# Thirty batch turns of a two-layer graph kernel: the rolled loop over batches written out as straight code with constant waits

## The chip, the cores and the metric

One core of one Trainium2 chip runs the whole program. The metric is the device time of one execution in microseconds (us); lower is better. The engines are TensorE (PE, with its weight loads shown as PEld), VectorE (DVE), ScalarE (ACT), GpSimd (POOL) and SyncE (SP), which here issues all data transfers. A "q" behind an engine's name in a row (PEldq, DVEq, SPq) marks an instruction of that engine's sequencer.

## What is computed

The input x has 32 batches of 256 x 512 float32. Cut to what matters:

```python
h = relu(layernorm(x))                                # over the last axis
q, k = wq @ h, wk @ h                                 # per batch, 512 each
att = softmax(leaky_relu(q[None, :] + k[:, None]))    # 512 x 512
x = x + relu(adj @ (h @ att.T) + bm)                  # layer 0
h = relu(layernorm(x))                                # 256 x 512
z_l, z_g = h @ W_lang.T, h @ W_grav.T
K_l = rows_to_one(relu(cosines(z_l)) * not_eye * adj)
K_g = rows_to_one(exp(-dist2(z_g) / (2 * sigma**2)) * not_eye * adj)
x = x + ((w * K_l + (1 - w) * K_g) @ (h @ W_V.T)) @ W_O.T   # layer 1
```

## The kernel before, in words

**Work.** Each float32 matrix is split into a high and a low part, and each product is three matmuls (lines 319 to 321, 342 to 344). What doesn't depend on the batch (the products of the weights) is made in a prologue. Then each of the 32 batches needs the same work, and the kernel runs it as a software pipeline: one call of `turn(b, ...)` on each engine works on four neighbouring batches at once. On PE, turn b makes the two projections of batch b (`project`, L366), the weighted sum of layer 0 of batch b+1 (`weighted`, L334), the Gram matrix of batch b, the transposes of batch b+1, adjacency times h of batch b+2 (`adj_h`, L324), and the last product of batch b-1 (`mix`, L413); it ends with `transpose_h2` (L356, its transposes are line 362) and `values` (L395, which starts behind them). The transposes on line 362 come eight to a turn, and the first of the eight is used below as the mark at which one turn is cut from the next.

**Order.** Every engine's order is written out by hand, and the engines meet only through semaphores. All buffers are single or take turns by parity (`b.p`) and by batch modulo four (`b.x`, the four tiles `xt`). A wait compares a semaphore with a count that grows with the batch number.

**The loop.** B is 32, so `ROUNDS` (L210) is 7. Every engine runs turn 0 as straight code, then seven rounds of a hardware loop (`Fori`, L290 on SP, L306 on the other four) with four turns in its body, in which the counts of the waits are worked out in registers from the loop variable; turns 29 and 30 and the last turn are straight code again. Turns 1 to 28 are thus the loop's. Six times the loop jumps back, behind turns 4, 8, 12, 16, 20 and 24; the seventh time it goes on to turn 29.

**The small chain through memory.** Layer 0 needs the row of k values on all partitions. In turn b, DVE finishes them for batch b+2 in `top_q` (L823); SP writes them out (`write_k`, L231, the transfer k_scratch<-qk, L233) and reads them back to all partitions (`read_k`, L235, k_rows<-k_scratch, L237), with the norms' own pair in between and behind (L242, L246) and then a store of 512 KB and a load of 512 KB (L250, L229). In the next turn DVE takes the maximum (`max_of_q`, L827), clamps (L833), ACT makes exponentials (L560, L566), DVE makes the weights `pw` (L840), ACT their high part (L572) and DVE their low part `pw_lo` (`low_p`, L843, by way of L780); PE's `weighted` waits for these at L338 and starts at L342.

Of the kernel before, what the change touches and what calls it, by code (L numbers as in the profile page):

```python
# [32 lines left out]
Batch = namedtuple("Batch", "n p x round")  # L33

def after(b, k):
    return Batch(b.n + k, (b.p + k) % 2, (b.x + k) % 4, b.round + (b.x + k) // 4)

def graph_layers_kernel(nc, x, adj, adj_wq_wk, bm, wl, wg, wv, wo_t, gate_logit, log_sigma, out):  # L40
# [6 lines left out]
    B, C, N = x.shape  # L47
# [15 lines left out]
    with ctx:  # L63
# [143 lines left out]
        wl_in = [s.wl_in0, s.wl_in1, s.wl_in2, s.wl_in3]  # L207

        block = ctx.enter_context(nc.Block())
        ROUNDS = (B - 4) // 4  # L210

        def batch(n):
            return Batch(n, n % 2, n % 4, n // 4)
# [12 lines left out]
        @block.sync  # L226
        def _(sp):
            def load_x(b):
                sp.dma_start(xt[b.x][:, :, :], x_v[b.n]).then_inc(x_in[b.x], 16)  # L229

            def write_k(c):  # L231
                sp.wait_ge(s.q_top_done, c.n + 1)
                sp.dma_start(k_scratch[:, :], qk[:, FT:2 * FT + 1]).then_inc(s.k_out, 16)  # L233

            def read_k(c):  # L235
                sp.wait_ge(s.k_out, 16 * (c.n + 1))
                sp.dma_start(k_rows[:, :, :].rearrange("q p s -> q (p s)"),  # L237
                             k_scratch.rearrange("p s -> (p s)").partition_broadcast(P)).then_inc(s.k_in, 16)

            def write_norms(e):  # L240
                sp.wait_ge(s.norms_done, (RT + 1) * (e.n + 1))
                sp.dma_start(norm_scratch[:, :], norms[:, :, :].rearrange("p s r -> p (s r)")).then_inc(s.norm_out, 16)  # L242

            def read_norms(e):
                sp.wait_ge(s.norm_out, 16 * (e.n + 1))
                sp.dma_start(norm_rows, norm_scratch.rearrange("p s -> (p s)").partition_broadcast(P)).then_inc(s.norm_in, 16)  # L246

            def store(b):
                sp.wait_ge(s.added, RT * (b.n + 1))
                sp.dma_start(out_v[b.n], result[:, :, :]).then_inc(s.stored, 16)  # L250

            for k in range(FT):
                sp.dma_start(stage_a[:, k, :], wl[k * P:(k + 1) * P, :]).then_inc(wl_in[k], 16)
            load_x(FIRST)
            sp.dma_start(wcat[:, :, :], adj_wq_wk.rearrange("(r p) o -> p r o", p=P)).then_inc(s.weights_in, 16)
            sp.dma_start(bm_col[:, :], bm.rearrange("(r p) -> p r", p=P),
                         allow_slow_non_contiguous=True).then_inc(s.small_in, 16)
            sp.dma_start(stage_b[:, :, :], wg.rearrange("(t p) d -> p t d", p=P)).then_inc(s.wg_in, 16)
            sp.dma_start(gate_in[:, 0:1], gate_logit.partition_broadcast(P)).then_inc(s.small_in, 16)
            sp.dma_start(gate_in[:, 1:2], log_sigma.partition_broadcast(P)).then_inc(s.small_in, 16)  # L260
            for i, stage in enumerate(wv_stage):
                sp.dma_start(stage[:, :, :],
                             wv.rearrange("(t p) d -> p t d", p=P)[:, 2 * i:2 * i + 2, :]).then_inc(s.wvo_in, 16)
            for k, stage in enumerate(wo_stage):
                sp.dma_start(stage, wo_t[k * P:(k + 1) * P, :]).then_inc(s.wvo_in, 16)
            load_x(batch(1))
            sp.dma_start(adj_off[:, :, :], adj.rearrange("(r p) m -> p r m", p=P)).then_inc(s.adj_in, 16)
            load_x(batch(2))

            def turn(b, norm0, load, finish):  # L270
                a, e = after(b, 2), after(b, -1)
                if norm0:
                    write_k(a)
                write_norms(b)
                if norm0:
                    read_k(a)
                read_norms(b)
                if finish:
                    store(e)
                    if load:  # L280
                        load_x(after(e, 4))

            write_k(FIRST)
            read_k(FIRST)
            sp.wait_ge(s.wv_lo_done, FT)
            load_x(batch(3))
            write_k(batch(1))
            read_k(batch(1))
            turn(FIRST, True, False, False)
            with sp.Fori(0, ROUNDS) as i:  # L290
                for k in range(1, 5):
                    turn(Batch(4 * i + k, k % 2, k % 4, i + k // 4), True, True, True)
            for n in range(4 * ROUNDS + 1, B - 1):
                turn(batch(n), n + 2 < B, False, True)
            write_norms(batch(B - 1))
            read_norms(batch(B - 1))
            store(batch(B - 2))
            for r in range(RT):
                sp.wait_ge(s.added, RT * (B - 1) + r + 1)
                sp.dma_start(out_v[B - 1][:, r, :], result[:, r, :]).then_inc(s.stored, 16)  # L300
            sp.wait_ge(s.stored, 1 + 16 * (B - 1 + RT))

        def run_batches(eng, turn, last_turn):

            turn(batch(0), True, False)
            with eng.Fori(0, ROUNDS) as i:  # L306
                for k in range(1, 5):
                    turn(Batch(4 * i + k, k % 2, k % 4, i + k // 4), True, True)
            for n in range(4 * ROUNDS + 1, B - 1):
                turn(batch(n), n + 2 < B, True)  # L310
            last_turn(batch(B - 1), batch(B - 2))

        @block.tensor
        def _(pe):
# [194 lines left out]
            def last_turn(b, e):  # L509
# [25 lines left out]
                mix(b, 1)  # L535

            run_batches(pe, turn, last_turn)

        @block.scalar  # L540
        def _(act):
# [166 lines left out]
            def last_turn(b, e):  # L708
# [14 lines left out]
                high_kt(b)  # L723

            run_batches(act, turn, last_turn)

        @block.gpsimd
        def _(pool):
# [39 lines left out]
            def last_turn(b, e):  # L769
                power(rnorm, sq_guard[:, :], s.guard_done, b.n + 1, s.norms_done)  # L770

            run_batches(pool, turn, last_turn)

# [408 lines left out]
```

## Time and profile before

| what | value |
|---|---|
| median of 3 runs | 1138.14 us (1137.07 to 1139.42) |
| the profiled execution's own time | 1142.49 us |
| its span, first to last instruction | 1140.5 us |
| mean granted TensorE clock | 0.991 of full speed |
| busy: PE, PEld, DVE, ACT, POOL | 1091.7, 985.9, 908.1, 608.5, 75.2 us |
| packets on the instruction queues | 75 (1.23 MB) on queue 8, 46 (0.38 MB) on queue 14 |

The profiled execution took 4.35 us longer than the median of the runs. Busy shares are means over the span. Because matmuls overlap each other and their ends are modelled, a turn's cost is better read from its length, mark to mark, than from PE's busy time. "Issue" as the cause of idle time means that the engine waited for nothing that the profile shows.

### The profile page before, as it was taken

To read this page: it belongs to the slowest core of one execution; us is meant where nothing else is said; L and a number is where in the kernel's file an instruction comes from. 1 tells how busy PE (TensorE), PEld (TensorE's weight loads), DVE (VectorE), ACT (ScalarE), POOL (GpSimd) and SP (SyncE) were. 2 spreads that over 40 slices of the span, in tenths; PEclk is the share of its full clock that TensorE was granted. 3 is DMA by queue.
4 is the path that set the end of the run, shared out by engine and by line. 5 is a ranking of instruction groups with operands and counts; after the bars stand their busy time and mean duration, and the time that the engine had idled before them with its cause. 6 is when DMAs were issued, how large, how long until landed. Compare 5 with 4: busy or idle time off the path is not lost.

```text
span 1140.5 us, 20574 instructions
## 1 busy us (share of the span) xinstructions
PE 1091.7 (96%) x7152; PEld 985.9 (86%) x7152; DVE 908.1 (80%) x2700; ACT 608.5 (53%) x1150; POOL 75.2 (7%) x139
## 2 busy tenths in 40 slices
PE   8889999999998999999999999989999899999995
PEld 5788998889998999989998899979999899988974
DVE  4667888798887889878878888878887788897854
ACT  3555556466554556555555555555555555565531
POOL 0000000000000000000000000000000000000000
PEclk9899999999999999999999999999999999999998
DMA  6000221101212210222110121121011222102111
GB/s 232 20 12 22 59 59 59 57 6 59 58 59 61 59 26 34 58 61 59 59 59 17 46 59 58 59 61 44 24 50 59 61 59 59 34 27 58 40 29 46
DMA packets 39305, 58.92 MB, mean 52 GB/s; under 512 B 12048, under 2 KB 12560, under 8 KB 39184
## 3 DMA queue, kind: packets, MB, share of 16 engines
q1 hardware_dynamic: 39184, 57.31, 17.1%
q8 instruction: 75, 1.23, 0.5%
q14 instruction: 46, 0.38, 0.2%
HBM read 40.37 MB, written 16.92 MB: 50 GB/s over the span
## 4 chain that ended last, share of the span: by engine, by line
PE 75%; DVE 9%; DMA 6%; ACT 5%; issue 3%; POOL 0%; SPq 0%; DVEq 0%; ACTq 0%; POOLq 0%
PE bank L319 18%; PE bank L321 18%; PE bank L320 18%; PE bank L342 5%; PE bank L343 5%; PE bank L344 5%; DMA k_rows<-k_scratch 3%; DMA k_scratch<-qk 2%; PE bank L352 2%; PE bank L362 2%; PE bank L391 2%; PE bank L409 1%; ACT pw_hi L572 1%; ACT t_hi L587 1%; DVE gt_lo L820 1%
## 5 line engine op out<-in xcount | busy, mean ns | idle before, releaser
L342 PE MATMUL bank<-gt_hi,pw_hi 128*128 128x258 f32 x512 | 145.9, 285 | 7.6 <-DVE pw_lo L780 7.6
L343 PE MATMUL bank<-gt_lo,pw_hi 128*128 128x258 f32 x512 | 145.2, 284 | 0.0
L344 PE MATMUL bank<-gt_hi,pw_lo 128*128 128x258 f32 x512 | 145.1, 283 | 0.0
L780 DVE TENSOR_TENSOR t_lo<-bank,t_hi 128x512 fp32r<-128x512 f32 x128 | 88.1, 690 | 34.4 <-ACT t_hi L587 33.4
L587 ACT CAST v_hi<-bank 128x512 fp32r<-128x512 f32 x64 | 37.6, 587 | 143.8 <-PE bank L321 143.8
L576 ACT ACTIVATE yt<-bank,rinv_col 128x256 f32<-128x256 f32 x128 | 53.6, 472 | 109.1 <-DVE rinv_col L849 109.1
L342 PEld LDWEIGHTS bank<-gt_hi,pw_hi 128*128 128x128 f32 x512 | 97.6, 191 | 9.4 <-issue 3.5
L319 PE MATMUL bank<-t_hi,h2t_hi 128*128 128x512 f32 x256 | 103.2, 403 | 2.2 <-DVE t_lo L780 2.2
L319 PE MATMUL bank<-m_hi,h2t_hi 128*128 128x512 f32 x256 | 103.5, 404 | 0.0
L545 ACT ACTIVATE h<-xt,shift,rstd 128x512 f32<-128x512 f32 x128 | 97.2, 810 | 10.8 <-DVE shift L810 9.6
L321 PE MATMUL bank<-m_hi,h2t_lo 128*128 128x512 f32 x256 | 101.1, 395 | 0.0
L320 PE MATMUL bank<-m_lo,h2t_hi 128*128 128x512 f32 x256 | 101.0, 394 | 0.0
L321 PE MATMUL bank<-t_hi,h2t_lo 128*128 128x512 f32 x256 | 100.9, 394 | 0.0
L320 PE MATMUL bank<-t_lo,h2t_hi 128*128 128x512 f32 x256 | 100.6, 393 | 0.0
L319 PE MATMUL bank<-h2t_hi,ul_hi 128*128 128x256 f32 x320 | 90.7, 283 | 9.3 <-issue 7.5
L319 PE MATMUL bank<-h2t_hi,ug_hi 128*128 128x256 f32 x320 | 90.2, 282 | 8.1 <-issue 8.1
L343 PEld LDWEIGHTS bank<-gt_lo,pw_hi 128*128 128x128 f32 x512 | 97.5, 190 | 0.0
L344 PEld LDWEIGHTS bank<-gt_hi,pw_lo 128*128 128x128 f32 x512 | 97.2, 190 | 0.0
L572 ACT CAST pw_hi<-pw 128x512 fp32r<-128x512 f32 x128 | 73.2, 620 | 39.3 <-DVE pw L840 39.3
L732 POOL TENSOR_TENSOR rstd<-var_eps,minus_half 128x2 f32<-128x2 f32 x64 | 44.1, 689 | 719.2 <-DVE var_eps L793 719.2
L321 PE MATMUL bank<-h2t_hi,ul_lo 128*128 128x256 f32 x320 | 90.2, 282 | 0.0
L321 PE MATMUL bank<-h2t_hi,ug_lo 128*128 128x256 f32 x320 | 90.1, 282 | 0.0
(146 smaller groups left out, 3067.8 us busy)
## 6 DMA issues: line engine op xcount, KB each, us to landing
xt<-in_x SPq DMA_DIRECT2D x32, 512.0 KB, 6.4
out_x<-result SPq DMA_DIRECT2D x31, 512.0 KB, 5.1
k_rows<-k_scratch SPq DMA_DIRECT2D x32, 320.0 KB, 3.8
stage_b<-norm_scratch SPq DMA_DIRECT2D x32, 256.0 KB, 4.5
stage_a<-in_wl SPq DMA_DIRECT2D x4, 256.0 KB, 3.8
stage_b<-in_wg SPq DMA_DIRECT2D x1, 1024.0 KB, 8.7
xt<-in_wv SPq DMA_DIRECT2D x1, 512.0 KB, 7.7
result<-in_wv SPq DMA_DIRECT2D x1, 512.0 KB, 7.9
```

Source lines behind the costliest of these rows:

```text
L319: nc.tensor.matmul(dst, lh, rh, start=(starts and n == 0), stop=False)
L320: nc.tensor.matmul(dst, lh, rl, start=False, stop=False)
L321: last = nc.tensor.matmul(dst, ll, rh, start=False, stop=(ends and n == len(pairs) - 1))
L342: nc.tensor.matmul(dst, pw_hi[:, j, ms], gt_hi[:, j, :], start=(j == 0), stop=False)
L343: nc.tensor.matmul(dst, pw_hi[:, j, ms], gt_lo[:, j, :], start=False, stop=False)
L344: last = nc.tensor.matmul(dst, pw_lo[:, j, ms], gt_hi[:, j, :], start=False, stop=(j == FT - 1))
L545: nc.scalar.activation(done[0][:, r, :], src[:, r, :], ACT.Relu, bias=shift[:, which, r:r + 1], scale=rstd[:, which, r:r + 1]).then_inc(do ...
L572: nc.scalar.copy(pw_hi[:, j, :], pw[:, j, :]).then_inc(s.pw_hi_done, 1)
L576: nc.scalar.activation(yt[:, m, :], bank[YT_BANK[m]][:, 0:C], ACT.Copy, scale=rinv_col[:, m:m + 1]).then_inc(s.yt_scaled, 1)
L587: nc.scalar.copy(dst, src).then_inc(done, 1)
L732: nc.gpsimd.tensor_tensor(dst, src, minus_half[:, :], ALU.pow).then_inc(done, 1)
L780: nc.vector.tensor_tensor(dst, src, f(hi), ALU.subtract).then_inc(done, 1)
```

## The change

On all five engines the loop is replaced by a Python loop that emits turns 1 to 30 one after the other, each with its batch number as a constant. The calls, their order, their flags (a load of x in turns 1 to 28, work on batch b+2 in turns 1 to 29), the buffers and the semaphores are the same. The waits compare with constants.

```diff
-        ROUNDS = (B - 4) // 4
...
             turn(FIRST, True, False, False)
-            with sp.Fori(0, ROUNDS) as i:
-                for k in range(1, 5):
-                    turn(Batch(4 * i + k, k % 2, k % 4, i + k // 4), True, True, True)
-            for n in range(4 * ROUNDS + 1, B - 1):
-                turn(batch(n), n + 2 < B, False, True)
+            for n in range(1, B - 1):
+                turn(batch(n), n + 2 < B, n + 3 < B, True)
...
             turn(batch(0), True, False)
-            with eng.Fori(0, ROUNDS) as i:
-                for k in range(1, 5):
-                    turn(Batch(4 * i + k, k % 2, k % 4, i + k // 4), True, True)
-            for n in range(4 * ROUNDS + 1, B - 1):
+            for n in range(1, B - 1):
                 turn(batch(n), n + 2 < B, True)
             last_turn(batch(B - 1), batch(B - 2))
```

## Rows read from the trace of the kernel before

**Rows 1.** The page: each engine's busy time, and the chain that ended last by engine.

```profile
PE 1091.7 (96%) x7152; PEld 985.9 (86%) x7152; DVE 908.1 (80%) x2700; ACT 608.5 (53%) x1150; POOL 75.2 (7%) x139
...
PE 75%; DVE 9%; DMA 6%; ACT 5%; issue 3%; POOL 0%; SPq 0%; DVEq 0%; ACTq 0%; POOLq 0%
```

**Rows 2.** Windows, mark to mark: ordinary turns within the loop's body.

```profile
core 0: us, PE busy (x) PEld busy (x) DVE busy (x) ACT busy (x) POOL busy (x), PEclk, DMA share, GB/s
119.57:152.21 32.64, 32.64 (x222) 29.97 (x220) 27.94 (x86) 18.48 (x35) 2.27 (x4) 1.00 0.21 52
...
420.39:453.03 32.64, 32.64 (x222) 29.97 (x221) 27.90 (x84) 18.48 (x35) 2.26 (x4) 1.00 0.19 51
```

**Rows 3.** Windows: the six turns with a jump back, then turns 5 to 28 together.

```profile
217.82:253.16 35.34, 33.28 (x221) 29.92 (x221) 27.68 (x84) 18.70 (x35) 2.26 (x4) 1.00 0.17 50
351.64:387.75 36.11, 33.16 (x222) 30.00 (x222) 28.38 (x88) 18.89 (x35) 2.27 (x4) 1.00 0.17 49
485.67:521.13 35.46, 33.01 (x221) 30.02 (x220) 27.59 (x83) 18.68 (x35) 2.27 (x4) 1.00 0.17 50
619.88:655.33 35.45, 33.17 (x222) 30.02 (x222) 28.26 (x88) 18.70 (x35) 2.27 (x4) 1.00 0.17 50
753.64:789.89 36.25, 33.10 (x221) 30.00 (x221) 28.33 (x88) 18.99 (x35) 2.27 (x4) 1.00 0.17 48
888.29:924.31 36.02, 33.09 (x222) 29.98 (x222) 28.34 (x88) 18.88 (x35) 2.27 (x4) 1.00 0.17 49
...
217.82:1023.51 805.69, 787.81 (x5282) 719.34 (x5281) 668.16 (x1993) 446.73 (x840) 54.38 (x96) 1.00 0.18 51
```

**Rows 4.** Windows: a fourth turn of the body, and turn 29, straight code.

```profile
184.85:217.82 32.97, 32.92 (x221) 29.98 (x220) 27.29 (x82) 18.70 (x35) 2.27 (x4) 1.00 0.14 51
...
1023.51:1057.82 34.31, 33.21 (x221) 30.14 (x221) 27.80 (x84) 18.67 (x35) 2.27 (x4) 1.00 0.18 49
```

**Rows 5.** Sequencer instructions of lines 306 and 290: ns min/median/max, first and last start.

```profile
L306 PEldq COMPARE_BRANCH  x7: 83/4766/5135, 220.6 to 1026.3; - x7
...
L306 ACTq COMPARE_BRANCH  x7: 40/45/45, 221.7 to 1027.5; - x7
...
L306 DVEq COMPARE_BRANCH  x7: 60/68/68, 222.4 to 1028.1; - x7
...
L290 SPq COMPARE_BRANCH  x7: 40/45/50, 225.2 to 1029.6; - x7
```

**Rows 6.** Waits over the whole run: us in total, times, longest us.

```profile
PE bank L319 <- issue: 15.6, 12, 1.9
...
PE bank L342 <- DVE pw_lo L780: 7.6, 9, 3.1
...
DVE q_max L829 <- issue: 12.3, 3, 4.2
```

**Rows 7.** Instruction queues: whole run; one round, turns 5 to 8; three turns, 10 to 12.

```profile
q8 instruction: 75, 1.23, 0.5%
q14 instruction: 46, 0.38, 0.2%
...
q8 instruction: 10, 0.16, 0.5%
q14 instruction: 6, 0.05, 0.2%
...
q8 instruction: 5, 0.08, 0.4%
q14 instruction: 2, 0.02, 0.1%
```

**Rows 8.** Timeline, turn 5's start: DVE's maximum behind the jump back.

```profile
227.21 0.39 DVE L829 TENSOR_REDUCE q_max<-k_rows 128x1 f32<-128x128 f32 x1 [4.22 <-issue]
```

**Rows 9.** The k write: its landing in an ordinary turn, and behind turns 7 and 27.

```profile
L233 SPq DMA_DIRECT2D k_scratch<-qk x1: 319/319/319, 119.5 to 119.5; - x1
...
DMA to landing us min/median/max: 1.4/1.4/1.4
...
L233 SPq DMA_DIRECT2D k_scratch<-qk x1: 332/332/332, 318.5 to 318.5; - x1
...
DMA to landing us min/median/max: 3.2/3.2/3.2
...
L233 SPq DMA_DIRECT2D k_scratch<-qk x1: 332/332/332, 989.5 to 989.5; - x1
...
DMA to landing us min/median/max: 4.1/4.1/4.1
```

**Rows 10.** Timeline: the weighted sum's first matmul in turns 8, 28 and 29.

```profile
332.49 0.36 PE L342 MATMUL bank<-gt_hi,pw_hi 128*128 128x258 f32 x1 [0.16 <-DVE pw_lo L780]
...
1004.36 0.36 PE L342 MATMUL bank<-gt_hi,pw_hi 128*128 128x258 f32 x1 [1.04 <-DVE pw_lo L780]
...
1038.59 0.36 PE L342 MATMUL bank<-gt_hi,pw_hi 128*128 128x258 f32 x1 [1.10 <-DVE pw_lo L780]
```

**Rows 11.** DMA issues on the page: KB each, median us from issue to landing.

```profile
out_x<-result SPq DMA_DIRECT2D x31, 512.0 KB, 5.1
k_rows<-k_scratch SPq DMA_DIRECT2D x32, 320.0 KB, 3.8
```

## The prediction

> **What bounds the kernel now.** I read the page first [rows 1]: PE is busy for 1091.7 of 1140.5 us and holds 75% of the chain that ended last, so the end moves only with PE. "Issue" holds another 3% of that chain. Next come the windows from mark to mark. Turns inside the loop's body repeat at exactly 32.64 us, at a granted clock of 1.00, and PE is busy for all of it [rows 2]. That is the floor of a turn. The turns that begin with a jump back are the long ones: 35.34, 36.11, 35.46, 35.45, 36.25 and 36.02 us [rows 3]. The third view is the waits [rows 6]: PE sat idle for 15.6 us on "issue" in 12 stretches at line 319, which is two for each of six jumps. The fourth is the loop's own line [rows 5]. PE's branch takes 83 ns where it falls through and 4766 ns at the median where it jumps. It is issued while some microseconds of matmuls are still queued, and these hide part of it. The branches of the other engines take 40 to 68 ns, but DVE's first work behind the one of turn 5 starts 4.22 us late for no wait that the profile shows [rows 8], and three such stretches make 12.3 us [rows 6]. So a jump is slow because the target's code is not there, and the instruction queues say the same: one round of four turns takes 10 packets on queue 8, while three of its turns without the jump take 5 [rows 7].
>
> **The change, part by part.** (1) The six jumps go on PE. The six turns add up to 214.63 us [rows 3], and six at the floor [rows 2] would be 195.84, so 18.79 us lie on the path. This price is taken from turn lengths and so holds everything that happens in them, PE's two idle stretches and whatever DVE's late start adds; the two are not added to each other. (2) The jumps go on DVE, ACT, POOL and SP too. That is inside the 18.79. Once PE's stall is gone, what is late next is the low part of the weights, and in turns 2 and 11 it is on time [rows 2]. (3) The register work for the counts and the seventh, fallen-through branch (83 ns) go. I cost them at nothing: they run on sequencers beside the array, and PE is busy for 32.64 of 32.64 us with them in place [rows 2]. If that cover were thinner than it looks, taking them away could only help. (4) More code is fetched once instead of fewer addresses over again. On PE this is no more traffic. The body is streamed in every round already, 5 packets in three turns, and the whole run has 75 on queue 8 [rows 7]; without some 3 extra at each jump, 57 are left. They carry 14304 matmuls and weight loads [rows 1] and the waits, so about 260 instructions each (an estimate), 1.8 packets a turn before and after. I take nothing for the streaming itself. The three turns from 387.75 to 485.67 us lasted 97.92, which is three times 32.64, with five of these packets arriving in them.
>
> (5) The packets fall elsewhere, and this is the one term that can have either sign. The k write usually lands 1.4 us after its issue, but 3.2 and 4.1 us behind turns 7 and 27 [rows 9]. In the turn that uses it the weighted sum then starts late, by an idle of 0.16 to 1.04 us, and 1.10 in turn 29 [rows 10]. I read this as an instruction packet in the same DMA engines' way: it happens in every fourth turn, where the loop's fixed layout puts the packet at the same place. All turns but the six of the jumps exceed the floor by this: 805.69 less 24 times 32.64 less 18.79 is 3.54 us in turns 5 to 28 [rows 3], and turns 4 and 29 add 0.33 and 1.67 [rows 4]. That is 5.54 us, nearly all of it in eight turns, or 0.7 us a hit. In straight code the packets come every 18 us (32.64 by 1.8) and drift through the turn. The chain is exposed from the k write's issue to the landing of the read, 1.4 and 3.8 us [rows 9, 11], some 5.3 with the gap between. A packet falls there in 5.3/18, or 0.29, of the turns: 8.5 of 29, by 0.7 us, is 6.0 us. The term is thus 0.4 us of loss. Its bounds are no hit at all, 5.5 us of gain, and 1.67 us [rows 4] in 8.5 turns, 14.2 us, which is 8.7 us of loss. I take the middle one since the same sizes of transfers and packets meet.
>
> **The sum.** 18.8 less 0.4 is 18.4 us. The profiled execution would go from 1142.49 to 1124.1 us, its span from 1140.5 to 1122.1. That execution stood 4.35 us above the median of the runs, and I carry this over: 1138.14 less 18.4 is 1119.7, and I give 1119.5.
>
> [...] The branch that jumps on PE has a median record of 4766 ns, and the ones that fall through or belong to other engines 40 to 83 ns [rows 5]. [...]
>
> **Rivals.**
> - *The late k chain stays in the six turns.* PE's idle stretches may hide that the weights would have been late anyway. For it: DVE started 4.22 us late in turn 5 [rows 8], PE waited for the low part of the weights in 9 places for 7.6 us [rows 6], and turn 29, straight code with no jump before it, still took 34.31 us [rows 4]. Against it: turns 2 and 11, also without a jump before them, are at the floor. If each of the six keeps between 0.7 and 1.67 us [rows 4], 4.2 to 10.0 us come off the gain: 1124 to 1130, say 1126. Chance 0.11.
> - *Code that fitted is now fetched and waited for: slower.* A round's instructions on ACT, SP and POOL are few (35 and 4 a turn on ACT and POOL [rows 2]). Their packets of 8 KB (0.38 MB by 46 [rows 7]) hold half of PE's 260, some 130 instructions. Straight code makes ACT cross into a new packet about 8 times in 28 turns, and SP and POOL together some 5 times. If each of 13 crossings cost what a jump costs now, 18.79/6 or 3.13 us, that would be 40.7 us of loss against 18.8 of gain: 1160. It decides from 1.45 us a crossing. Against it: DVE has 84 instructions a turn [rows 2], crosses such a boundary about every one and a half turns already, and keeps the floor. Chance 0.06.
> - *The stall isn't the jump's*: the turns stay long for a reason that comes back every fourth turn, such as the buffers' turn by four, and only the branch records go. 1138. Against it: the two idle stretches begin within 5 us of the branch and nowhere else. That the diff leaves a loop on some engine is not to be seen in it: both places where loops stand are replaced. Chance 0.04.
> - *The packets hardly meet the k chain any more*: 18.8 plus up to 5.5 gives 1114. Chance 0.03.
>
> **How the numbers follow.** The forecast has 0.76, and by its own bounds runs from 1115 to 1124 or so. The range 1115.5 to 1126.5 takes in these and the better part of the first rival; the slower case, no change, and the far gain are left out. Faster by over 0.2% (2.3 us, about what a measurement of this kernel can tell from no change): 0.76 + 0.11 + 0.03 = 0.90. Within it: 0.04. Slower: 0.06.
>
> **What would show it right or wrong.** Right: no branch record of microseconds on PE, no idle on "issue" at line 319 in the turns, no 4 us of it before DVE's maximum, some 57 packets on queue 8 instead of 75, turns at 32.64 us with about eight or nine of them longer by 0.3 to 1.7, and in these a k write or read that lands late and PE waiting for the low part of the weights. Wrong on the first step: turns 5, 9, 13 and so on still above 35 us. Wrong on the fourth: idle on "issue" at places that come back at the spacing of the packets. Wrong on the fifth: turns off the floor in more than 12 places or by over 1.7 us, or a waiting time for the weights above 10 us.

## The result, and the profile after

The changed kernel took 1125.23 us at the median of four executions (1123.14 to 1127.79), against 1138.78 for the kernel before beside it: a ratio of 0.9881, 95% interval 0.985 to 0.9912, or 13.6 us less. Measured twice more beside the kernel before, on chips 7 and 0, it gave 1119.45 against 1136.29 (0.9856, 0.9841 to 0.987) and 1125.41 against 1138.40 (0.9889, 0.9864 to 0.9914). The gain is thus 13 to 17 us where 18.6 was forecast. The profiled execution took 1123.14 us, 19.35 less than the profiled one of before.

The page, as in [rows 1, 7]: the chain by engine, and the packets of the two instruction queues.

```profile
PE 1087.6 (97%) x7152; PEld 985.7 (88%) x7152; DVE 907.4 (81%) x2700; ACT 607.2 (54%) x1150; POOL 75.2 (7%) x139
...
q8 instruction: 58, 0.95, 0.3%
q14 instruction: 35, 0.29, 0.1%
...
PE 77%; DVE 10%; ACT 6%; DMA 5%; issue 1%; POOL 0%; SPq 0%; DVEq 0%; POOLq 0%
```

"Issue" fell from 3% of the chain to 1%, and queue 8 from 75 packets to 58. The windows, with the columns of [rows 2]: turn 2, then turns 5, 9, 13, 17, 21 and 25, which had the jumps, then 10 and 28, the longest now, and turns 5 to 28 together.

```profile
119.95:152.59 32.64, 32.64 (x222) 29.97 (x220) 27.89 (x86) 18.46 (x35) 2.27 (x4) 1.00 0.21 52
218.14:250.81 32.67, 32.67 (x221) 29.90 (x221) 27.72 (x84) 18.67 (x35) 2.26 (x4) 1.00 0.21 52
349.40:383.03 33.63, 32.87 (x222) 29.93 (x221) 27.67 (x84) 18.67 (x35) 2.26 (x4) 1.00 0.20 50
482.37:515.01 32.64, 32.64 (x222) 29.87 (x220) 27.27 (x82) 18.69 (x35) 2.27 (x4) 1.00 0.21 51
613.09:645.73 32.64, 32.64 (x222) 29.97 (x221) 27.90 (x86) 18.48 (x35) 2.27 (x4) 1.00 0.18 51
743.65:776.29 32.64, 32.64 (x221) 29.96 (x220) 28.30 (x88) 18.47 (x35) 2.26 (x4) 1.00 0.20 52
875.28:907.92 32.64, 32.64 (x221) 29.97 (x220) 27.93 (x86) 18.46 (x35) 2.27 (x4) 1.00 0.21 52
383.03:416.95 33.92, 32.95 (x221) 30.00 (x221) 27.78 (x84) 18.66 (x35) 2.27 (x4) 1.00 0.17 50
973.67:1007.81 34.14, 33.05 (x221) 30.07 (x221) 27.81 (x84) 18.66 (x35) 2.27 (x4) 1.00 0.16 50
218.14:1007.81 789.67, 785.79 (x5281) 719.48 (x5281) 667.66 (x1993) 445.72 (x840) 54.37 (x96) 1.00 0.19 51
```

The floor is unchanged. The six turns that made 214.63 us [rows 3] now make 196.86, and turns 5 to 28 fell from 805.69 to 789.67. The waits of PE, against [rows 6], have no "issue" on a matmul any more; the wait for the low weights stays:

```profile
PE bank L335 <- DVE pw_lo L773: 6.8, 7, 2.9
```

VectorE's maximum in turn 5 starts 0.02 us behind the landing of the k rows, where it had stood idle on "issue" for 4.22 us [rows 8]. Those 4.22 us are not all VectorE's stall. In turn 5 of the kernel before the k rows were read late too, at 221.5 us, and landed 4.2 us on:

```profile
L237 SPq DMA_DIRECT2D k_rows<-k_scratch x1: 320/320/320, 221.5 to 221.5; - x1
...
DMA to landing us min/median/max: 4.2/4.2/4.2
```

The maximum at 227.21 us thus came 1.6 us behind the landing, and over the six turns with a jump 0.6 to 1.6 us. The rest of the idle time was a wait for the k rows that the view puts down to "issue". In turn 28 the write of k still lands late, 4.0 us after its issue, and the weighted sum with it, as in [rows 9, 10]. These are VectorE's timeline in turn 5, the k write behind turn 27 (its lines of the tile's view), and TensorE's timeline in turn 28:

```profile
224.88 0.39 DVE L822 TENSOR_REDUCE q_max<-k_rows 128x1 f32<-128x128 f32 x1 [1.55 <-DMA k_rows<-k_scratch]
...
L232 SPq DMA_DIRECT2D k_scratch<-qk x1: 332/332/332, 974.1 to 974.1; - x1
...
DMA to landing us min/median/max: 4.0/4.0/4.0
...
988.61 0.36 PE L335 MATMUL bank<-gt_hi,pw_hi 128*128 128x258 f32 x1 [1.09 <-DVE pw_lo L773]
```

### The profile page after: what moved, and what is told of

Its sections match the earlier page's. It is cut to its first block, busy times and chain, and to the rows that moved or that the text cites. A ratio compares the mean times of both kernels' runs of the same rounds, so it can differ in the third digit from the quotient of the medians.

```text
span 1121.4 us, 19305 instructions
## 1 busy us (share of the span) xinstructions
PE 1087.6 (97%) x7152; PEld 985.7 (88%) x7152; DVE 907.4 (81%) x2700; ACT 607.2 (54%) x1150; POOL 75.2 (7%) x139
## 4 chain that ended last, share of the span: by engine, by line
PE 77%; DVE 10%; ACT 6%; DMA 5%; issue 1%; POOL 0%; SPq 0%; DVEq 0%; POOLq 0%
PE bank L312 19%; PE bank L314 19%; PE bank L313 18%; PE bank L335 5%; PE bank L336 5%; PE bank L337 5%; DMA k_rows<-k_scratch 3%; PE bank L345 2%; PE bank L355 2%; PE bank L384 2%; DMA k_scratch<-qk 1%; DVE stats L778 1%; ACT pw_hi L565 1%; PE bank L402 1%; ACT t_hi L580 1%
## 5 line engine op out<-in xcount | busy, mean ns | idle before, releaser
L313 PE MATMUL bank<-h2t_lo,ul_hi 128*128 128x256 f32 x320 | 90.6, 283 | 0.0
```

What stands on the lines that cost most here:

```text
L313: nc.tensor.matmul(dst, lh, rl, start=False, stop=False)
```

## The experiments

The theory: a taken jump waits for the target's code, on TensorE and on VectorE at once, and this costs a turn some 3 us. Rivals: one engine's stall only covers lateness that would stay; the long turns come from something with a period of four; the small engines pay as well. Twelve runs followed: ten other kernels, and the changed kernel twice more. Each ratio is to the kernel before, measured beside it on the same chip. Straight code ran beside the kernels with a part of the loop left, the one with two jumps, and the one with both k slots in one tensor; the kernels with the hint, with two scratch tensors, with the early k and with the moved head have only the kernel before beside them.

### The change again

> The changed kernel once more, beside the kernel before on the same chip, for a firmer ratio and a second profile. Theory A (the jumps of the loop cost 3.1 us each, the drifting instruction packets give back less than 1 us in all): 17 to 19 us below the kernel before in every comparison. Rival R (the drift costs several us in many executions and little in the one that was profiled): 12 to 14 us below, and a profile in which the turns exceed 32.64 us by 10 us or more in all, instead of the 6.7 us of the first profile.

1119.45 us against 1136.29, 16.8 less. All turns from 2 to 29 together stood 4.2 us above the floor in this profile, so the drift costs as little as in the first profile and the rival R falls on that side; yet the gain is between the two forecasts. Its own turn 1 was 1.5 us longer, because the granted clock stood at 0.50 for 3.4 us of it (0.95 on the mean of the turn). These are the turn, and 3.2 us within it:

```profile
85.49:119.82 34.33, 34.33 (x220) 31.17 (x221) 25.94 (x77) 18.49 (x35) 2.01 (x4) 0.95 0.08 18
...
86.60:89.80 3.20, 3.20 (x9) 2.43 (x9) 1.29 (x2) 0.63 (x2) 0.00 (x0) 0.50 0.64 125
```

### TensorE alone in the loop

```diff
+            if eng is nc.tensor:        # e1; in e2 "is not nc.tensor", SP's loop kept too
+                turn(batch(0), True, False)
+                with eng.Fori(0, ROUNDS) as i:
...
+                return
             turn(batch(0), True, False)
             for n in range(1, B - 1):
```

> TensorE alone keeps the loop, the other four engines are straight code. Theory A (TensorE's own two idle stretches behind each jump make the price, 15.6 us of idle time in the trace of before): 12 to 18 us slower than the changed kernel, with a branch record of 4 to 5 us and the idle time on issue at the first projections back, and VectorE's maximum directly behind the landing of the k rows. Rival B (the late start of VectorE makes the price, and TensorE's idle time only hides it): at most 5 us slower.

1134.53 us, 15.1 above the change (ratio 0.9982, 0.9969 to 0.9994). Its windows of turns 5 and 9, and who waited for whom:

```profile
217.38:252.22 34.84, 33.14 (x221) 30.00 (x221) 28.31 (x88) 18.88 (x35) 2.27 (x4) 1.00 0.16 50
350.60:386.06 35.46, 33.13 (x221) 29.99 (x221) 28.32 (x88) 19.01 (x35) 2.28 (x4) 1.00 0.15 49
...
PE bank L322 <- issue: 13.3, 12, 2.2
```

The 12 idle stretches are back, 13.3 us in all, and no stretch on "issue" is listed for VectorE's maximum. TensorE's stall alone makes nearly the whole price. Turn 17 of this profile took 37.57 us, and it held 3.4 us at a granted clock of 0.50:

```profile
618.89:656.46 37.57, 34.54 (x221) 31.42 (x220) 28.38 (x88) 19.14 (x35) 2.27 (x4) 0.95 0.17 46
```

### TensorE straight, the other four in the loop; and VectorE alone

> TensorE is straight code, the other four engines keep the loop. If the stalls on TensorE and on VectorE lie beside each other and each alone would make the turn long: the maximum of VectorE starts 8.7 to 9.4 us behind the mark as before, the weighted sum then at 15.4 to 16.1 instead of 13.57, so 2 to 2.5 us for each of six turns and 11 to 15 us more than the changed kernel. If TensorE's stall alone is the price (theory A in its narrow form): within 3 us of the changed kernel.

1137.64 us, 18.2 above the change and a little above the kernel before (1.0018, 1.0005 to 1.0031). The windows of turns 5 and 9, then VectorE's and TensorE's timelines in turn 5:

```profile
217.54:252.48 34.94, 33.19 (x222) 30.07 (x221) 27.76 (x84) 18.69 (x35) 2.27 (x4) 1.00 0.16 49
350.40:385.79 35.39, 33.23 (x221) 30.08 (x220) 27.57 (x84) 18.67 (x35) 2.27 (x4) 1.00 0.15 48
...
226.52 0.39 DVE L835 TENSOR_REDUCE q_max<-k_rows 128x1 f32<-128x128 f32 x1 [3.78 <-issue]
...
233.28 0.36 PE L348 MATMUL bank<-gt_hi,pw_hi 128*128 128x258 f32 x1 [1.09 <-DVE pw_lo L786]
```

TensorE has no jump, but VectorE was idle for 3.78 us before its maximum, which started 1.7 us behind the landing of the k rows (1.7 to 3.4 us in the six turns), and the weighted sum, 6.8 us behind it, waits. To see whether VectorE is enough, it alone got the loop (the same edit with `nc.vector`):

> VectorE alone keeps the loop. If the late maximum of VectorE behind a jump is what made TensorE-straight, others-rolled slow: six turns at 35 to 36 us again, 14 to 18 us slower than straight code, idle time on issue before the maximum in each of the six. If it took another engine's loop as well (ScalarE or SyncE late): at most 8 us slower.

1142.66 us, 17.3 above straight code beside it (1.004, 1.0021 to 1.0059). VectorE's wait in this kernel, and its turn 5:

```profile
DVE q_max L832 <- issue: 30.5, 6, 6.0
...
217.67:253.18 35.51, 33.25 (x222) 30.11 (x221) 27.74 (x84) 18.67 (x35) 2.26 (x4) 1.00 0.15 48
```

All six jumps show now, with 5.1 us of idle time each, of which 2.0 to 4.3 us lie behind the landing of the k rows. So the two stalls run side by side, and either one alone costs 15 to 18 us: writing out one of the two engines would have brought 2 us or nothing.

### The three small engines in the loop

The same edit with `eng is nc.scalar or eng is nc.gpsimd`, and SyncE's loop kept.

> TensorE and VectorE straight; ScalarE, GpSimd and SyncE keep the loop, in which they never stalled in the trace of before (branches of 45 ns). If only the two engines with long bodies pay for a jump: as straight code within 1.5 us, with fewer packets on queue 14 (about 27 instead of 35) and perhaps 1 us less for the meetings that these made in turns 7, 10 and 20. If the small bodies pay too (an issue of SyncE or a first instruction of ScalarE that starts late behind the jump): 3 us or more above straight code, in the turns behind a jump.

1124.53 us, against 1125.41 for straight code beside it: no difference. Queue 14 carried 27 packets instead of 35, so the code of these three loops was not fetched again in every round; with VectorE alone in the loop the queue carried 54. Turn 10 was at the floor (32.64 us), turns 7 and 20 were not (33.06 and 33.22). The last rival falls.

### Two jumps instead of six

```diff
-        ROUNDS = (B - 4) // 4
+        ROUNDS = (B - 4) // 8
...
-                for k in range(1, 5):
+                for k in range(1, 9):
```

> Loops of three rounds with eight turns in the body on all engines: two jumps instead of six, the other turns straight. Theory A (a fixed price of 3.1 us a jump): 6.3 us slower than the changed kernel, a third of the way back. Rival C (the turns are long because of something that returns every fourth turn, not because of the jump): as slow as the kernel before.

1125.95 us, 6.5 above the change (0.9914, 0.99 to 0.9927). Windows of turns 9 and 17, behind the two jumps, and of turn 13:

```profile
348.85:385.21 36.36, 34.45 (x221) 31.42 (x220) 28.15 (x88) 18.89 (x35) 2.26 (x4) 0.95 0.18 48
614.59:650.23 35.64, 33.38 (x221) 29.90 (x220) 27.19 (x82) 18.66 (x35) 2.27 (x4) 1.00 0.16 49
...
483.13:516.66 33.53, 33.02 (x221) 30.05 (x220) 27.68 (x84) 18.66 (x35) 2.26 (x4) 1.00 0.14 50
```

The two turns with a jump cost 3.7 and 3.0 us. Turn 9 held 3.4 us at a granted clock of 0.50 (0.95 on the mean), which is about 1.7 of its 3.7 us (an estimate: half of 3.4). Turns 5, 13 and 21 stand 0.9 to 1.0 us above the floor and turn 25 at it. A cause with a period of four turns is excluded as the source of the 3 us.

### The loop with a branch hint

```diff
-            with eng.Fori(0, ROUNDS) as i:
+            with nc.Fori(0, ROUNDS, engines=OrderedEngineSet([eng.engine]), hint_back_edge=True) as i:
```

```profile
L307 PEldq BRANCH_PREFETCH_HINT  x7: 36/36/45, 87.8 to 885.2; - x7
```

1131.07 us against 1139.59, 8.5 less (0.9919, 0.9898 to 0.994), where 13 to 17 were expected. The branch of the loop's line on TensorE (columns as in [rows 5]), two of TensorE's and VectorE's waits, and the windows of turns 5 and 13:

```profile
L307 PEldq COMPARE_BRANCH  x7: 88/1123/1682, 219.4 to 1017.1; - x7
...
DVE q_max L830 <- DMA k_rows<-k_scratch: 49.4, 31, 3.3
PE bank L343 <- DVE pw_lo L781: 15.4, 16, 3.3
...
216.63:250.38 33.75, 32.94 (x222) 30.00 (x221) 27.73 (x84) 18.68 (x35) 2.27 (x4) 1.00 0.17 51
...
482.00:516.47 34.47, 33.20 (x222) 29.99 (x221) 27.70 (x84) 18.67 (x35) 2.27 (x4) 1.00 0.16 50
```

The branch fell from 4766 to 1123 ns, no idle matmul is left on "issue", and VectorE's maximum starts right behind the landing of the k rows in all six turns. I read this as the fetch having been most of the branch's price; what the trace shows is that 3.6 us of the record went with the hint. But the six turns still exceed the floor by 9.0 us together: their packets (70 on queue 8) fall on the k write and read behind the mark, and PE now waits for the weights 16 times. This is the prediction's first rival, alive under the jumps and priced by it between 0.7 and 1.67 us a turn; it measures 1.5. In straight code these packets are gone with the jumps (58 on queue 8).

### What is left: the k chain

The k write of a batch taken out of the way of its read, by reading the values of the batch before; the attention of layer 0 is thereby left without its own k values:

```diff
-                sp.dma_start(k_scratch[:, :], qk[:, FT:2 * FT + 1]).then_inc(s.k_out, 16)
+                sp.dma_start(k_scratch[c.p][:, :], qk[:, FT:2 * FT + 1]).then_inc(s.k_out, 16)
...
-                sp.wait_ge(s.k_out, 16 * (c.n + 1))
+                sp.wait_ge(s.q_top_done, c.n + 1)
+                sp.wait_ge(s.k_out, 16 * max(c.n, 1))
...
-                             k_scratch.rearrange("p s -> (p s)").partition_broadcast(P)).then_inc(s.k_in, 16)
+                             k_scratch[1 - c.p if c.n else 0].rearrange("p s -> (p s)").partition_broadcast(P)).then_inc(s.k_in, 16)
...
-        k_scratch = nc.dram_tensor("k_scratch", [P, FT + 1], f32)
+        k_scratch = [nc.dram_tensor(f"k_scratch{i}", [P, FT + 1], f32) for i in range(2)]
```

> Straight code in which the k read of a batch takes the k values that were written one batch earlier, from one of two scratch tensors in turn, and so does not wait for its own write; the attention of layer 0 is left without its own k values (only batch 0 has them). All transfers, their sizes and the instruction packets stay. Theory H (what is left above 32.64 us a turn is the k write held up by an instruction packet): the turns go to the floor in at least 25 of 28, the waiting for the low part of the weights falls to that of the last turn (about 3 us), 3 to 6 us below straight code, so 20 to 23 us below the kernel before. Rival (something else in these turns is late): as straight code, 16 to 18 us below the kernel before.

1130.48 us, 9.1 below the kernel before: a miss. Reads in even turns landed some 1.5 us later than in odd ones: 7.2 us behind the mark against 5.8 at the median, and 5.5 us after their issue against 3.6. Was it the second tensor? The same with `[2, P, FT + 1]` in one tensor:

> The k values one batch stale once more, as in the run with two scratch tensors, but with both slots in one tensor, 2.5 KB apart, since with two tensors every second read took some 1.5 us longer and hid what was asked. The attention of layer 0 is left without its own k values. Theory H (a held-up k write makes turns long): all reads take the same, in turns 4, 8, 9, 13, 18, 23, 27 and 28 the read issues 1.7 to 2.2 us behind the mark instead of 2.6 to 4.4 and these turns are at the floor or within 0.4 us of it; the excess over 32.64 us falls from 4 to 7 us to under 2.5 us, and the kernel is 2 to 5 us faster than straight code of the same call. Rival (the read itself is what the packet holds up): the reads of these turns take 5 us and more, excess and time as for straight code.

1127.59 us, 2.2 above straight code: a miss again, and the alternation stays. The k reads behind the marks at 877 and 910 us, then the k write behind the mark at 811 us, and the windows of turns 9 and 23:

```profile
L237 SPq DMA_DIRECT2D k_rows<-k_scratch x1: 378/378/378, 879.4 to 879.4; - x1
...
DMA to landing us min/median/max: 3.5/3.5/3.5
...
L237 SPq DMA_DIRECT2D k_rows<-k_scratch x1: 364/364/364, 911.7 to 911.7; - x1
...
DMA to landing us min/median/max: 5.6/5.6/5.6
...
L232 SPq DMA_DIRECT2D k_scratch<-qk x1: 332/332/332, 811.6 to 811.6; - x1
...
DMA to landing us min/median/max: 3.5/3.5/3.5
...
350.51:383.31 32.80, 32.80 (x221) 30.08 (x221) 28.27 (x88) 18.48 (x35) 2.27 (x4) 1.00 0.21 51
811.23:844.03 32.80, 32.80 (x221) 30.07 (x221) 28.39 (x88) 18.50 (x35) 2.27 (x4) 1.00 0.17 51
```

The odd turns answer the question in part. Turns 9, 13, 23 and 27 have a packet near the write, which lands 3.0 to 3.5 us after its issue, and stand at 32.77 to 32.82 us, where straight code beside it had 33.49, 32.94, 32.99 and 33.42. With nobody waiting for the late write, these turns lost their excess. In the even turns the slow read hides it. Why every second read is slow here stays open.

Finishing k earlier instead:

```diff
                 if norm0:
                     adj_h(a, (0, 1))
+                    adj_h(a, (2, 3))
...
-                if norm0:
-                    adj_h(a, (2, 3))
...
+                if norm0:
+                    low_gt(a, 2, FT)
+                    top_q(a)
                 add_transpose(b)
-                if norm0:
-                    low_gt(a, 2, FT)
-                    top_q(a)
```

> Straight code in which all four tiles of adjacency times h come ahead of the two sets of transposes on TensorE, and VectorE finishes k before it adds the transposed Gram matrix; nothing is left out. The k write then issues 1 to 1.5 us earlier against the mark. Theory H: a hit by a packet, which makes the landing 1.3 to 2.8 us late where 1.6 are free, mostly disappears in the larger slack: 2 to 5 us below straight code, 19 to 22 below the kernel before. Rival (the order of the other work was better as it stood, the sum with the transposed part is late for the norms): a new wait of TensorE or ACT in every turn, 0.2 us or more each, 6 us or more slower than straight code.

1145.93 us (1.0055, 1.0036 to 1.0074), slower than the kernel before. The rival was right in its sign and in the engine that waits, TensorE, but not in what it waits for. A usual turn of this kernel, its first wait, and SyncE's timeline in it:

```profile
152.29:185.89 33.60, 33.00 (x221) 29.94 (x221) 28.01 (x84) 18.29 (x35) 2.27 (x4) 1.00 0.18 50
...
PE bank L312 <- DVE kt_lo L772: 19.5, 32, 1.4
...
151.48 0.33 SPq L232 DMA_DIRECT2D k_scratch<-qk  x1
154.19 0.33 SPq L241 DMA_DIRECT2D norm_scratch<-norms  x1
154.57 0.43 SPq L236 DMA_DIRECT2D k_rows<-k_scratch  x1
```

The two tiles of `adj_h` had filled the time in which the transposed mixing matrix is split, and every turn grew by 0.96 us. In a usual turn the earlier write won nothing either: the read stands behind the norms' write in SyncE's queue, which now came later.

In the turns with a packet it did win. The writes of turns 4, 9, 13, 18 and 28 land 1.4 to 1.5 us after their issue here, against 2.7 to 4.0 in the first profile of straight code, and they now issue 2.6 to 3.3 us ahead of the packet; those of turns 8, 23 and 27 take 3.2, 2.0 and 2.1 us. This is the write behind the mark at 657.78 us, turn 18:

```profile
L232 SPq DMA_DIRECT2D k_scratch<-qk x1: 332/332/332, 657.0 to 657.0; - x1
...
DMA to landing us min/median/max: 1.4/1.4/1.4
```

Over this kernel's own usual turn of 33.60 us, turns 2 to 29 exceed by 2.7 us in all, less than in any profile of straight code (4.2 to 7.2). Theory H had that part right. What is left sits where the packet now meets the issue of the read, which takes 1.4 to 1.7 us instead of 0.43 in turns 4, 8, 9, 13, 18 and 27.

The head of TensorE's loop moved against the instruction packets on queue 8 (16 KB each: 1.23 MB in 75), by asking for position 207:

```diff
-            with eng.Fori(0, ROUNDS) as i:
+            with nc.Fori(0, ROUNDS, engines=OrderedEngineSet([eng.engine]), head_slot={eng.engine: 207} if eng is nc.tensor else None) as i:
```

> The kernel before with the head of TensorE's loop moved to another place within its block of instructions (position 207), which moves all its instruction packets against the turns and changes nothing else. Theory H: the extra time of the turns before each jump (0.3 to 1.3 us in turns 4, 8, 16, 20, 24, 28) goes or moves to those turns in which a packet on queue 8 now starts within about 2 us of the k write; the jumps keep their price. With no such meeting 3 to 4 us below the kernel before, otherwise within 2 us of it. Rival (these turns are long for another reason): turns 4, 8, 16 and so on stay as they are wherever the packets fall.

The trace shows the edit in two places. TensorE has an eighth branch record, at 89.2 us ahead of the first round, where the kernel before has seven; queue 8 still carries 75 packets. And TensorE's second idle stretch behind each of the six jumps ends at another matmul, `h2t_hi` with `ul_lo`, where in the kernel before it ends at `h2t_hi` with `ug_hi`. I read this as a packet that begins at another instruction. The branch, and the end of the second stretch in turn 5:

```profile
L307 PEldq COMPARE_BRANCH  x8: 83/4690/5116, 89.2 to 1031.3; - x8
...
230.56 0.28 PE L322 MATMUL bank<-h2t_hi,ul_lo 128*128 128x256 f32 x1 [1.83 <-issue]
```

1145.84 us (1.0055, 1.0034 to 1.0077). In the turns before the jumps the packets arrived where they had before, 0.6 to 1.3 us behind the mark in turns 4, 8, 12, 16 and 28, so there this run could not tell the theory of the packets from its rival. In turns 20 and 24 they came 2 us ahead of the mark instead of 0.8 and 0.5 behind it; the writes landed 1.4 us after their issue, and both turns took 32.67 us instead of 33.04 and 33.12. That speaks for the packets, but not alone: with the three small engines in the loop a packet as early in turn 8 went with a landing of 2.8 us. With the head moved the jumps cost more in this run: TensorE's second stall behind them grew (18.7 us idle on "issue" in all, against 15.6), and the six turns exceed the floor by 22.9 us instead of 18.8. Some of that is the clock: turn 21 held 3.4 us at 0.50, and the mean granted clock of the timed executions was 0.987 against 0.990 for the kernel before beside them, which is 3 of the 6.3 us (an estimate: that difference times 1146 us).

## Why the prediction was right, and where it was too high

The time fell, by a mechanism of the right kind and place, to within the range; the size was 5 us too large. That the range held it is partly luck. The prediction gave its own forecast 1115 to 1124 us and the stretch above to the first rival, and 1125.23 lies in that stretch although the rival did not come true: the six turns went to the floor, with one exception. The bounds of its fifth step, 5.5 us of gain and 8.7 of loss, would have given the forecast 1113.8 to 1128.0, and the text narrowed them without giving a reason.

- **Steps 1 and 2, the jumps: right in the trace.** Forecast 18.79 us; the six turns fell by 214.63 less 196.86, or 17.77. That what is late next would be on time held in five of the six. The reading that VectorE started 4.22 us late was too large, since only 1.6 us of that idle time lie behind the landing of the k rows; the forecast does not use it. The prediction did not add the two engines' stalls, which the runs with one loop confirm: 15.1 us for TensorE's and 17.3 for VectorE's against 13.0 to 16.8 for both.
- **Step 3, the register work: right.** The floor is 32.64 us with and without it.
- **Step 4, streaming: right.** 58 packets came where 57 were forecast, and no matmul waited on "issue". The slower rival is excluded.
- **Step 5, the drift: right in size, with one cause more.** Turns 2 to 29 exceed the floor by 6.7, 4.2 and 7.2 us in three profiles of straight code; 6.0 was forecast. A packet on queue 8 starts 0.5 to 1.5 us behind the mark in eight turns (4, 8, 9, 13, 18, 23, 27, 28; 8.5 were forecast), and in each the k write lands 2.6 to 4.4 us behind the mark instead of 1.3 to 1.8. The turns off the floor by more than 0.06 us number 12, 9 and 13, so the sign "in more than 12 places" was met once, counting three of under 0.2 us; none is off by more than 1.55 us. Turns 7, 10 and 20 have another form: the issue of the k read itself takes 1.4 to 2.0 us instead of 0.4, with a packet of queue 14 at the same time. These are SyncE's timeline in turn 10 of straight code, and the instruction packets between 384.7 and 386.7 us:

```profile
384.80 0.33 SPq L241 DMA_DIRECT2D norm_scratch<-norms  x1
385.18 1.64 SPq L236 DMA_DIRECT2D k_rows<-k_scratch  x1
...
q14 instruction: 1, 0.01, 6.0%
```

- **The sum: the step that missed is the last one, "I carry this over".** The trace-to-trace gain is 19.35 us, close to the forecast. Of it, 17.6 us are in turns 2 to 29, which exceed the floor by 24.3 us before and 6.7 after. Another 1.9 us are in the stretch behind the last mark, which took 52.00 us at a mean clock of 0.86 before and 50.13 at 0.88 after. The change did not make those: other profiles have 50.2 to 52.8 us there, with a loop and without. But the profiled execution of before stood 3.71 us above the median of the four timed beside the changed kernel, and the one after stood 2.09 below its own, which is the 5.8 us between 19.35 and 13.55. The prediction took such a distance to be a fixed offset. It is not: in the twelve later runs the profiled execution stands between 2.5 us below and 4.4 above its own median. So the terms came from one slow execution, and at least a part of its excess must have been in them. Which part stays open, since the executions without a profile show no turns.

## What to carry to other kernels

Here a loop's jump was cheap on the three engines whose bodies were not fetched again (1124.53 us against 1125.41 for straight code, 27 packets on queue 14), and cost 2.5 us on TensorE alone and 2.9 on VectorE alone, whose bodies were (15.1 and 17.3 us for six jumps); read the branch record of each engine and the "issue" idle time behind it, and write out every engine that stalls, since a second one can hold the whole price. The engines with small bodies, ScalarE with 35 instructions a turn and GpSimd with 4 among them, kept their loop here at no cost. Take a forecast's terms from more than one execution, and when the profiled one stands off its median, count the distance as uncertainty of the terms rather than carry it over as an offset.

## What was not expected of the hardware

- Instruction packets and small transfers meet. In turns 2 to 29 of the fourteen profiles, 123 k writes (2.5 KB) have a packet of queue 8 that starts between 1 us before and 2 us behind their issue, and 118 of them land 2.6 to 4.2 us after it. Of 257 with no such packet from 3 us before to 4 us behind, 201 land within 1.5 us and two take 2.7 us or more. All 41 issues of the k read that took over 1 us (of 392; the usual is 0.3 to 0.4) have a packet of queue 8 or 14 that starts within 1 us of them. The kernel with the early k moved the write off the packet and its landing went back to 1.4 us. No run removed a packet alone, so why they hold each other up is not shown.
- The granted clock fell to 0.50 for 3.4 us within a turn that begins with a jump in four of the seven profiles whose TensorE or VectorE jumps (turn 17 with TensorE alone in the loop, 9 with two jumps, 21 with the moved head, 25 with VectorE alone), 9 to 14 us behind the mark, at about the end of a stretch of 1.9 to 2.8 us in which TensorE had stood idle. In the profiles without such jumps no turn from 2 to 29 shows it; the one profile of the kernel before, with idle stretches of up to 1.9 us, does not either. That the stalls bring it about is not shown.
- A hinted loop has branches of 1123 ns at the median on TensorE instead of 4766, and VectorE's maximum no longer waits beyond the landing of the k rows (49.4 us in 31 places, all of it for the landing, none on "issue").
- The k read of values written one turn earlier took 5.5 us in one turn and 3.6 in the next with two tensors, 5.6 and 3.5 with one (medians of even and odd turns); in straight code beside the second of these it took 3.9 and 3.7.
